# Unread products and moved chunks of work in TensorE's order, in the first layer of a four-layer graph network

**Profiler page.** One profiled execution on the slowest core, in us unless ns is written; L12 is line 12 of the kernel. 1 busy time (PEld: TensorE's weight loads), 2 busy tenths in 40 slices (PEclk: granted clock), 3 DMA queues, 4 the chain that ended last, 5 costly groups with the idle time before them and its releaser, 6 DMA issues.

```text
span 236.2 us, 6842 instructions; the slowest of 8 cores (232.4 to 236.2 us)
## 1 busy us (share of the span) xinstructions
PE 214.9 (91%) x2517; PEld 154.8 (66%) x2517; DVE 167.4 (71%) x430; ACT 116.2 (49%) x313; POOL 33.9 (14%) x64
## 2 busy tenths in 40 slices
PE   7969999999987899999999997989799977999890
PEld 7846735677777666667579886877565544678650
DVE  3475748887945597877897586888776568757551
ACT  2431154035441845502564489999965537674300
POOL 6140124768504200000000000000000000000000
PEclk9997869999999999999999999999999999999999
DMA  6999300000000595000000000000029900000001
GB/s 153 298 322 335 116 1 6 6 0 3 0 3 1 89 166 105 0 0 4 1 6 3 3 0 3 1 4 0 3 83 272 323 37 0 3 0 3 0 6 51
DMA packets 2198, 14.23 MB, mean 60 GB/s; under 512 B 240, under 2 KB 496, under 8 KB 880
## 3 DMA queue, kind: packets, MB, share of 16 engines
q1 hardware_dynamic: 2016, 11.64, 15.8%
q0 software_dynamic: 144, 2.10, 5.3%
HBM read 15.57 MB, written 0.26 MB: 67 GB/s over the span
## 4 chain that ended last, share of the span: by engine, by line
PE 49%; DVE 8%; issue 5%; ACT 4%; DVEq 0%; ACTq 0%
PE ps L1103 9%; PE ps L1403 5%; PE ps L1763 3%; PE ps L1811 3%; PE ps L1861 3%; PE ps L1430 3%; PE ps L1305 3%; PE ps L1800 3%; ACT adjM L1544 2%; DVE picks L1977 2%; PE ps L1791 2%; PE ps L1447 2%; DVE adjM L1636 2%; PE ps L1078 2%; PE ps L1369 2%
## 5 line engine op out<-in xcount | busy, mean ns | idle before, releaser
L1544 ACT ACTIVATE adjM<-ps,nmax 128x128 f32<-128x128 f32 x64 | 22.7, 381 | 2.1 <-DVE nmax L1628 2.1
L184 PE MATMUL ps<-ones 128*128 128x128 f32 x120 | 19.8, 320 | 2.3 <-POOL ones L454 1.5
L1103 PE MATMUL ps<-adjT,hn 128*64 128x256 f32 x192 | 21.8, 382 | 0.0
L184 PEld LDWEIGHTS ps<-ones 128*128 128x128 f32 x120 | 18.0, 230 | 3.8 <-issue 3.7
L1103 PEld LDWEIGHTS ps<-adjT,hn 128*64 128x64 f32 x192 | 13.3, 137 | 7.4 <-issue 1.0
L1544 ACT ACTIVATION_READ_ACCUMULATOR adjM<-ps,nmax 128x1 f32 x64 | 14.3, 223 | 0.0
L490 POOL TENSOR_TENSOR dd<-dd,beta 128x640 f32<-128x640 f32 x8 | 10.9, 1370 | 22.4 <-DVE beta L941 13.6
L1447 PE MATMUL ps<-ident,adjM 128*128 128x128 f32 x64 | 9.8, 278 | 3.6 <-DVE adjM L1636 3.6
L1323 DVE SCALAR_TENSOR_TENSOR picks<-picks 128x512 f32<-128x512 f32 x16 | 10.3, 687 | 3.9 <-PE ps L1763 2.8
L1315 ACT ACTIVATE picks<-ps,w_s 128x512 f32<-128x512 f32 x16 | 10.1, 685 | 5.4 <-PE ps L1305 4.3
L1628 DVE TENSOR_REDUCE nmax<-ps 128x4 f32<-128x512 f32 x16 | 10.9, 687 | 2.3 <-PE ps L1436 2.3
(11 more groups left out here) (333 smaller groups left out, 487.8 us busy)
## 6 DMA issues: line engine op xcount, KB each, us to landing
adjT<-adj_t SPq DMA_DIRECT2D x8, 1024.0 KB, 13.8
adj<-adj_n POOLq DMA_DIRECT2D x1, 2048.0 KB, 16.6
w_s<-w SPq DMA_DIRECT2D x1, 1701.0 KB, 23.5
w_s<-w SPq DMA_DIRECT2D x1, 704.5 KB, 8.5
w_s<-w SPq DMA_DIRECT2D x1, 257.0 KB, 3.6
xs<-x SPq DMA_DIRECT2D x1, 256.0 KB, 2.6
out<-adj SPq DMA_DIRECT2D x2, 128.0 KB, 2.6
```

Source lines behind the costliest of these rows:

```text
L184: nc.tensor.matmul(bank[b][:, 0:P], ones[:, :], ones[:, :], start=True, stop=True)
L1103: mm = nc.tensor.matmul(hid_in[a][half(par), :], hn[:, q, :], adjT[:, q, at:at + HALF // 2], start=False, stop=q == T - 1, skip_group_chec ...
L1544: nc.scalar.activation(Pb[:, s % 2, par, i, :], bank[2 * (s % 2) + par][:, i * COLS:(i + 1) * COLS], ACT.Exp, bias=top_g[:, s, par, i:i + ...
```

**Timings so far.**

- profiled execution, device time: 237.81 us
- its span, slowest core (5): 236.2 us
- spans of the cores: 232.4 to 236.2 us
- PE busy: 214.9 us (91%)
- DVE busy: 167.4 us (71%)
- ACT busy: 116.2 us (49%)

**Computes.**

```python
h = x @ W
s = leaky_relu(h @ a_node, 0.2)
alpha = softmax(where(H.T > 0, s, NEG), -1)             # 64 edges over 1024 nodes
agg = alpha @ h
beta = sigmoid((h @ a_gn)[:, None] + (agg @ a_ge)[None])
all_he = elu(beta * h + (1 - beta) * agg)               # node, edge, feature
industry = (adj / max(adj.sum(-1), 1)) @ (x @ W_ind)    # neighbours and degrees
he = elu(agg)
se = tanh(he @ fcW + fcb) @ av
coefs1 = softmax(where(H > 0, se, NEG), -1)
g = einsum('ne,nef->nf', coefs1, all_he)
coefs2 = softmax(attn_scores(stack(industry, g)), -1)
out = coefs2[0] * industry + coefs2[1] * g
```

**Modification.** TensorE gets one unread product ahead of the wait for `top_row`. The two unread products ahead of the attention transposes become five, and no longer stand behind the wait for `rank_out`, which moves down ahead of `neighbours(0)`; the two behind the transposes become three. They go into bank 0 instead of bank 7. One unread product is put ahead of the slot scores. `neighbours(1)` moves ahead of `gathered(0)`. Behind `neighbours(2)` the wait for `scored` comes first, then two unread products, `gathered(2)` and `degrees(2)`, and then the wait for `g_s` and the second slot scores. VectorE copies the edge score column ahead of the masked minimum instead of behind it.

```diff
                 nc.tensor.matmul(bank[6], ones2[:, :], MT[:, :], start=True, stop=True).then_inc(k_["count"], 1)
+                eng.wait_ge(k_["proj_s"], 3)
+                unread(1, 0)
                 eng.wait_ge(k_["top_row"], 1)
...
-                eng.wait_ge(k_["rank_out"], 1)
-                unread(2, 7)
+                unread(5, 0)
                 eng.wait_ge(k_["alpha_exp"], 1)
                 for tt in range(TT):
                     mm = nc.tensor.transpose(bank[6][:, columns_of(tt)], LG[:, columns_of(tt)], ident[:, :])
                 mm.then_inc(k_["alpha_t"], 1)
-                unread(2, 7)
+                unread(3, 0)
                 eng.wait_ge(k_["proj_s"], 6)
...
                 nc.tensor.transpose(bank[2][0:1, 0:P], cmax[:, :], ident[:, :]).then_inc(k_["cmax_t"], 1)
+                eng.wait_ge(k_["rank_out"], 1)
                 neighbours(0)
...
+                unread(1, 6)
                 eng.wait_ge(k_["slots_chosen"], SLOTS)
...
                 nc.tensor.transpose(bank[6][0:F, 0:P], he[:, :], ident[:, :]).then_inc(k_["heT_p"], 1)
+                neighbours(1)
                 gathered(0)
...
-                neighbours(1)
                 degrees(1)
                 neighbours(2)
+                eng.wait_ge(k_["scored"], 1)
+                unread(2, 6)
                 gathered(2)
-                eng.wait_ge(k_["scored"], 1)
+                degrees(2)
                 eng.wait_ge(k_["g_s"], 2)
                 slot_scores(1).then_inc(k_["small_s"], 1)
-                degrees(2)
                 gathered(3)
...
                 eng.wait_ge(k_["se"], 1)
+                st.did(nc.vector.tensor_copy(aggx[:, F + 1:F + 2], bank[6][:, 3 * P:3 * P + 1]))
                 nc.vector.tensor_tensor(sc[:, :, :], NN[:, :, :],
                                         bank[6][:, 2 * P:2 * P + E].unsqueeze(1).to_broadcast([P, T, E]),
                                         ALU.min).then_inc(k_["scored"], 1)
-                st.did(nc.vector.tensor_copy(aggx[:, F + 1:F + 2], bank[6][:, 3 * P:3 * P + 1]))
                 shifted(0)
```

**Outcome.** Run time went down by 0.57%.

The kernel takes 235.32 us (median of 7 runs, against 236.64 us for 7 runs of the kernel before); the ratio is 0.9943, with a 95% interval of 0.9916 to 0.9969.

The account below looks back on a forecast made before the run. TensorE, nearly always busy at about 15 to 40 us with its clock falling to 1.2 GHz, was taken as the bound. Terms -2.2, -0.6 and +1.2 us gave -1.6 us, about 235.0, raised to 235.2 us; range 233.6 to 237.3 us.

Parts of the forecast that it names:

- clock falls: First layer, about 15 to 40 us: TensorE drops to 1.2 GHz after thin work; denser work should prevent this.
- early fall: First clock fall, core 5 at 18 to 20 us: shortened on some cores, -0.6 us on average.
- moved chunk: `neighbours(1)` ahead of `gathered(0)`: adds nothing to PE, though it delays first gather and edge scores by about 1 us.
- late fall: Second clock fall, core 5 from 28 until 34 us: gone, -2.2 us.
- extra products: Eight more unread products, 2.5 us in all, roughly half falling into existing waits: +1.2 us.
- the discount: One of eight cores may still fall, so the forecast stays above 235.0 us, at 235.2 us.
- The strongest rival: First layer: falls stay, extra products take about 0.6 us each and lengthen the chain, about 237.6 us; slower given 0.21.

Follow-up runs that it names:

- early part alone: Kernel before plus only the unread products ahead of `top_row` and around the attention transposes, with the `rank_out` wait moved down: 235.91 us, ratio 0.9970.
- late part alone: Kernel before plus only `neighbours(1)` moved, unread products ahead of both slot scores, `degrees(2)` reordered and VectorE's copy first: 238.56 us, ratio 1.0082.

**Why the prediction came close, and which terms were wrong.**

The prediction was 235.2 us, and 235.32 us was measured. That the clock falls would go was right. The sizes of three terms were not, one cause was missing, and the closeness of the total is in part luck.

**The main cause, as forecast.** The gain is clock that TensorE no longer loses in the first layer. In the profiled execution of the kernel before, six of eight cores ran at 1.2 GHz for a while between 16 and 22 us and six between 24 and 34 us; after the change none did in either stretch (one fell at 34.2 us). On the core that was slowest before, the stage from the transpose of `amax` to the products with `rdeg`, the stretch in which the change acts, took 28.10 us instead of 31.18 us. Each half does its own part: with the early part alone no core had the early fall and four the late one, at 235.91 us; with the late part alone four had the early one and one the late one, at 238.56 us. With the whole change but the moved chunk of neighbour products put back, the late fall was on four cores again, so it is the moved chunk that keeps it away, and the unread products alone do not (over all runs 33 of 80 cores kept a mean clock of 0.995 or more, against 30 of 48 with the chunk moved). The early fall was on one core of eight with the new order and no extra products, so moving the wait for `rank_out` goes most of that way by itself. The Trainium skill, "TensorE: Matmul & The Clock Gate", Part 1, says that the monitor's window runs freely and does not start with the kernel; that cores running the same program differed in which fall they had in this layer (core 0 the early one alone, core 7 the late one alone) agrees with this, but does not prove it, as the cores also reached the stage up to 1.1 us apart.

**The late fall, -2.2 us: too small, and read from the wrong pair.** The prediction took the difference between the slowest core (5, 236.2 us) and one without the late fall (0, 234.0 us). But the clock of core 0 fell once more, from 72.5 to 75.9 us, later than the table of stretches goes (busy us and instructions of PE, PEld, DVE, ACT and POOL, then the clock of 0.63 and the DMA):

```profile
72.00:74.00 2.00, 2.00 (x14) 2.00 (x13) 1.75 (x8) 0.33 (x1) 2.00 (x7) 0.63 0.00 0
```

So core 0 had two falls of 3.4 us, and core 5 one of 3.4 and one of 6.8 us. Between the transpose of `cmax` and the products with `rdeg`, core 5 took 24.15 us before and core 0 21.53 us, which makes its late fall worth 2.6 us. With the early part alone, the three cores with a late fall of 6.8 us took 2.4 to 2.6 us longer for the stage than the four without.

**The early fall, -0.6 us on average: right.** From the transpose of `amax` to that of `cmax` the six cores with it took 6.77 to 7.03 us, and the two without it 5.92 us: about 1 us each, or 0.7 us over eight cores.

**Extra products, +1.2 us: mis-sized.** At the full clock they cost 0.2 us. From the `amax` transpose to the `cmax` transpose a core took 5.92 us before, 5.61 us with the new order without the extra products, and 5.70 us with the five of the early part: they fill waits, and the wait for `rank_out` had cost more than they do. For the whole stage, cores without a fall took 27.25 us with the early part alone and 27.36 us with all eight extra products and the chunk in its old place. So the three in the late part, with what else moves there, cost 0.1 us.

**The moved chunk "adds nothing": wrong.** With it, the stage is 0.7 us longer (28.10 against 27.36 us), and the span of a core at the full clock 1.0 us (231.5 against 230.5 us), because the first gather comes behind it and VectorE then idles 0.74 us, and TensorE waits for VectorE later. The prediction named this delay and gave it no term. The chunk buys the late fall on four of eight cores, and the time is the same either way: 235.32 us with the chunk moved, 235.13 us with it put back. The +1.2 us that was put down for products was by chance nearly the cost of products and chunk together.

For the slowest core's stage the terms now add up: late fall -2.6 us, early fall -1.1 us, early part at the full clock -0.2 us (5.92 to 5.70 us), late products +0.1 us, moved chunk +0.7 us, together -3.1 us, and 3.08 us was measured.

**The slowest core: two errors that cancel.** The prediction gave core 5 a gain of 1.6 us and took 0.2 us of it off for another core that may still fall. Core 5 gained 4.8 us between the two profiled executions, the mean core 1.8 us over all runs, but the slowest core only 1.3 us, since one of eight that falls is enough to keep the time up. In the profiled execution after the change it was a core that stood still for 0.93 us at 33.3 us, in the midst of a gather, and then ran at half clock. The gain was put too low and the discount too low, and that the total came within 0.2 us of the measured time is luck.

**Code fetch: missing from the sum and from the rivals.** TensorE stops where its next 16 KB of code has not arrived: 33 of 72 profiled cores paused ahead of the same matmul, counted from the start of the program, and each went on 1.1 to 1.6 us after the end of its first packet of code. This packet falls in the time in which the adjacency loads fill the DMA engines, and the place where it is needed lies within the slot scores, 80 short products that run in 1.2 us. Between the kernel before and the changed one this stop has little weight in the first layer, as before the change one core alone paused there, for 0.17 us. It weighs in the partial kernels. With the order of the change and without its extra products, six of eight cores paused there for up to 1.55 us, the two with the longest pauses then fell in clock, and the time was 238.68 us; there the packet started at 20.2 to 21.3 us, and with the whole change by 20.1 us. With every product of the change in place but twelve matmuls fewer at the very start, all eight paused for 1.57 to 2.39 us, seven fell, and the time was 242.28 us. With the late part alone (238.56 us) two cores paused, for 0.21 and 0.48 us, and the second of them set the time with a fall of 10.3 us. That the pauses set off these falls is likely and not shown: one core paused for 1.57 us and did not fall, and most falls of the kernel before came without a pause. Nor is it shown that the extra products help by the place in the code that they take up: with twelve matmuls more at the start in their stead, the packet came later and not sooner (23.2 to 25.1 us), and the time was 245.24 us.

**A gain from outside the change.** A pause of 0.42 to 1.01 us in the third layer on all eight cores is gone, on the core that was slowest before 0.46 us of it. It goes with the place in the code: with twelve matmuls more at the start of the kernel before, and nothing else changed, no core had this pause, and with twelve fewer at the start of the changed kernel six of eight cores had it again (0.50 to 1.04 us). The place is not all of it, as other kernels with a changed first layer had it on two to eight cores or on none.

**The strongest rival**, extra products at half clock at about 237.6 us, would have needed the falls to stay, and they did not. The kernels that did get slower had both pauses and falls, which this rival does not hold.

What stays open: why the first code packet came at 21.7 to 25.4 us in the three kernels with another start, whether a pause sets off a fall, and what the extra products are worth for the slowest core beside the new order. No run held the packet's time fixed while it changed the waits.

**What to carry to other kernels.**

When a group of very short products stands in a stretch where bulk loads fill the DMA engines, look at TensorE's timeline for a pause put down to "issue" at the same instruction on several cores, and compare kernels by the count of instructions ahead of it; any added or removed instruction moves such a place, so an edit in one layer can cost or give time in another. Judge a change against clock falls by all cores and over the whole span: count the falls and compare the cores that have none, since the slowest core mixes luck, length and clock, and a core that looks clean in one stretch may fall in another. Test filler and reordering apart, each with the other in place: here one moved piece saved falls and cost as much in length.

**What the runs showed of the hardware that was not expected.**

- Pauses of TensorE for code came at a fixed instruction, ahead of the 206th or 207th recorded matmul of the program in every kernel that had them: the 72nd product of the slot scores with the new order and no extra products, and with the whole change and twelve matmuls fewer at the start; the 70th with one more unread product ahead; the 60th with twelve matmuls more. They lasted 0.17 to 2.57 us.
- On the 33 cores that paused there, PE went on 1.1 to 1.6 us after the end of the 16 KB packet; the packet itself took 0.9 to 1.6 us.
- Twelve matmuls more or fewer in a stretch that computes nothing made three kernels 2.3% to 3.0% slower.
- A late fall of the clock that lasted 6.8 us cost a core 2.4 to 2.6 us of the stage, one that lasted 3.4 us 1.05 us (with the early part of the change alone).
- None of 224 executions of a core with the kernel before reached a mean clock of 0.995; after the change 30 of 48 did.
